# Sorting the edges and projecting the nodes in one part, taken in turn on one core

### What does this kernel compute?

```
h = jnp.maximum(_layernorm(x, axis=-1), 0.0)
x = x + _L0_gnn_ref(h, src, dst, W, al, ar, b)      # three layers
h = jnp.maximum(_layernorm(x, axis=-1), 0.0)
x = x + _L1_gnn_ref(h, src, dst, Wq, bq, Wk, bk, Wv, bv, Wo, bo)

def _gat_layer(x, W, al, ar, b, src, dst, apply_act):
    h = (x @ W).reshape(N_NODES, HEADS, HEAD_DIM)
    el = jnp.einsum('nhd,hd->nh', h, al)
    er = jnp.einsum('nhd,hd->nh', h, ar)
    e = jax.nn.leaky_relu(el[src] + er[dst], negative_slope=0.2)
    ...  # softmax over the edges of a node, weighted sum of h[src], + b, leaky_relu
```

### Which lines change?

`sort_edges` and the first `project` become one function, `sort_and_project`. VectorE's program puts blocks of the projection between the steps of the sort: after each linked step `PACE` = 1.2 blocks, ahead of each wait for TensorE `TRIP` = 5, ahead of the gathered windows `FETCH` = 12, and what is left at the end. TensorE's program is laid out to match: the sort's turns stand behind given blocks. VectorE scales and shifts x into `hidden`; ScalarE's copy of the turned block takes the relu. Products have 2 PSUM buffers in place of 4, and the sort's results share two. The sort's direct DMAs move from SyncE's queue to GpSimd's, the loops over the batches on VectorE and TensorE are unrolled, and the clear of the gathered rows moves from GpSimd in `project` to VectorE at the start of the first attention layer. `project` itself stays for the later q, k, v projection.

```diff
...
-def sort_edges(nc, k, src, dst, graphs):
+class Beside:
+
+
+    def __init__(self, one):
+        self.one, self.n, self.due, self.pace = one, 0, 0.0, 0.0
+
+    def more(self, n):
+        for _ in range(min(n, NBK - self.n)):
+            self.one(self.n)
+            self.n += 1
+
+    def step(self):
+        self.due += self.pace
+        self.more(int(self.due))
+        self.due -= int(self.due)
+
+
+TRIP = 5
+FETCH = 12
+PACE = 1.2
+RP = 4
+
+
+def sort_and_project(nc, k, src, dst, graphs, x, table):
...
-        p_there, p_back = s.ps("p_there", [P, 512]), s.ps("p_back", [P, 512])
-        p_count, p_flags = s.ps("p_count", [P, 512]), s.ps("p_flags", [P, 512])
-        p_local, p_index = s.ps("p_local", [P, 512]), s.ps("p_index", [P, 512])
-        p_next = s.ps("p_next", [P, 512])
+        p_cross = [s.ps(f"p_cross{i}", [P, 512]) for i in range(2)]
+        p_there, p_back = p_cross
+        p_count = p_flags = p_cross[0]
...
+            def load(a, last=False):
+                sp.wait_ge(hid, a.i * BATCH)
+                load_nodes(sp, x, xin[:, a.s], a.i, x_loaded[a.s], last)
+
+            def store(a):
+                sp.wait_ge(taken, (a.i + 1) * BATCH + 1)
+                sp.dma_start(table[bass.ds(a.i * (BATCH * P), BATCH * P), :].rearrange("(b p) f -> p b f", p=P),
+                             rows_out[:, a.q]).then_inc(table_stored[a.q], 16)
+
...
+            pool.wait_ge(counted, 10)
+            pool.wait_ge(sorted_, 1)
+            for g, graph in enumerate(graphs):
+                pool.dma_start(graph.edges[0:2 * P, :].rearrange("(p r) c -> p (r c)", r=2), pair[0][:, g, :]).then_inc(listed, 16)
+                pool.dma_start(graph.edges[2 * P:2 * P + 2, :], none[0:2, 0:P]).then_inc(listed, 16)
...
-            ch = Chain(dve, chain)
+            def normalise(n):
+                i, b = n // BATCH, n % BATCH
+                if b == 0:
+                    dve.wait_ge(scaled, i + 1)
+
+                dve.wait_ge(hid_turned, n)
+                dve.tensor_scalar(hidden[:, n % RP, :], xin[:, i % RP, b, :], rstd[:, i % RP, b:b + 1], move[:, i % RP, b:b + 1],
+                                  ALU.mult, ALU.add).then_inc(hid, 1)
+
+            def statistics(n):
+                i, b = n // BATCH, n % BATCH
+                if b == 0:
+                    dve.wait_ge(x_loaded[i % RP], (i // RP + 1) * 32)
+                dve.bn_stats(stats[:, i % RP, b, :], xin[:, i % RP, b, :]).then_inc(stats_ready, 1)
+
+            def variance(i):
+                dve.wait_ge(stats_ready, (i + 1) * BATCH + i)
+
+                dve.sem_inc(passed, 1)
+                for b in range(BATCH):
+                    last = dve.bn_aggr(mv[:, i % RP, b, :], stats[:, i % RP, b, :])
+                last.then_inc(stats_ready, 1)
+                dve.wait_ge(stats_ready, (i + 1) * (BATCH + 1))
+                dve.tensor_scalar(rstd[:, i % RP], mv[:, i % RP, :, 1], EPS, None, ALU.add).then_inc(variances, 1)
+
+            def scale(i):
+                dve.wait_ge(roots, i + 1)
+                dve.reciprocal(rstd[:, i % RP], rstd[:, i % RP]).then_inc(inverted, 1)
+                dve.wait_ge(inverted, i + 1)
+                dve.scalar_tensor_tensor(out=move[:, i % RP], in0=mv[:, i % RP, :, 0], scalar=-1.0, in1=rstd[:, i % RP],
+                                         op0=ALU.mult, op1=ALU.mult).then_inc(scaled, 1)
+
+            def block_of_nodes(n):
+                if n + 3 < NBK:
+                    normalise(n + 3)
+                if n % BATCH == 1 and n // BATCH + 1 < NBATCH:
+                    scale(n // BATCH + 1)
+                if n + 2 * BATCH < NBK:
+                    statistics(n + 2 * BATCH)
+                if n % BATCH == BATCH - 1 and n // BATCH + 2 < NBATCH:
+                    variance(n // BATCH + 2)
+
+            beside = Beside(block_of_nodes)
+
+            class Steps(Chain):
+                def link(self, ins):
+                    at = self.done(ins)
+                    beside.step()
+                    self.eng.wait_ge(self.sem, at)
+
+            ch = Steps(dve, chain)
...
+            dve.sem_inc(hid, (RP - 1) * BATCH)
+            for i in range(2):
+                for b in range(BATCH):
+                    statistics(i * BATCH + b)
+                variance(i)
+            scale(0)
+            for n in range(3):
+                normalise(n)
+            beside.pace = PACE
...
                 dve.sem_inc(ready_there, 1)
+                there_at[level] = beside.n + 1
+                beside.more(TRIP)
                 dve.wait_ge(there, level)
...
+            count_at.append(beside.n + 1)
+            beside.more(TRIP + 2)
...
+            beside.more(FETCH)
             dve.wait_ge(fetched, fetched_before + 16 * n * 2)
...
+            flags_at.append(beside.n + 1)
+            beside.more(TRIP)
+            dve.wait_ge(flags_summed, 1)
+            ch.link(dve.tensor_copy(flags[:], p_flags[:, 0:FLAGS]))
...
-            ch.link(dve.tensor_copy(flags[:], p_flags[:, 0:FLAGS]))
+                for j in range(3):
+                    t = g * 3 + j
+                    from_p = p_cross[t % 2][:, 0:NBK]
+                    beside.more(TRIP if t == 0 else 1)
+                    dve.wait_ge(dealt_turned, t + 1)
...
+            beside.more(NBK)
...
+            def rectify(a, b):
+                n, r = a.i * BATCH + b, (a.h * BATCH + b) % RP
+                act.wait_ge(hid_turned, n + RP)
+
+                act.wait_ge(multiplied, n)
+                nc.scalar.activation(hidden_t[:, r].rearrange("p c n -> p (c n)"), p_turned[r][:, 0:F], ACT.Relu).then_inc(hid_copied, 1)
+
+            def take(a, b):
+                n, r = a.n(b)
+                act.wait_ge(multiplied, n + RP)
+                if b == 0:
+                    act.wait_ge(table_stored[a.q], a.pairs * 16)
+                nc.scalar.copy(rows_out[:, a.q, b, :], p_product[r][:, 0:ROW])
+                nc.scalar.copy(k.er[:, bass.ds(n * (2 * HEADS), 2 * HEADS)], p_product[r][:, ROW:WCOLS]).then_inc(taken, 1)
+
...
+            def turn_hidden(n):
+                pe.wait_ge(hid, n + (1 + (RP - 1) * BATCH))
+
+                pe.wait_ge(hid_copied, n)
+                for c in range(2):
+                    last = nc.tensor.transpose(p_turned[n % RP][:, c * P:(c + 1) * P], hidden[:, n % RP, c * P:(c + 1) * P],
+                                               k.ident[:])
+                last.then_inc(hid_turned, 1)
+
+            def multiply(n):
+                pe.wait_ge(hid_copied, n + RP)
+
+                pe.wait_ge(taken, n)
+                for c in range(2):
+                    last = nc.tensor.matmul(p_product[n % 2][:, 0:WCOLS], hidden_t[:, n % RP, c, :], k.w_gat[:, 0, c, :],
+                                            start=(c == 0), stop=(c == 1))
+                last.then_inc(multiplied, 1)
+
...
+            pe.sem_inc(hid_turned, RP - 1)
+            pe.sem_inc(multiplied, RP - 1)
+            for n in range(2):
+                turn_hidden(n)
+            for n in range(NBK):
+                if n + 2 < NBK:
+                    turn_hidden(n + 2)
+                multiply(n)
+                for level in range(1, 8):
+                    if n == there_at[level]:
+                        turn_there(level)
+                    if n == back_at[level]:
+                        turn_again(level)
+                if n == count_at[0]:
+                    count_rows()
+                if n == flags_at[0]:
+                    sum_flags()
+                for t in range(3 * NG):
+                    if n == dealt_at[t]:
+                        turn_dealt(t)
...
                 for h in range(RG):
+                    sp.wait_ge(averaged, (h + 1) * BATCH)
                     load_own(Batch(0, h))
...
-                dve.sem_inc(averaged, AHEAD)
+                for h in range(RG):
+                    if layer == 0:
+                        dve.memset(rows[:, h], 0.0).then_inc(rows_clear, 1)
+                        dve.wait_ge(rows_clear, h + 1)
+                    dve.sem_inc(averaged, BATCH)
                 for h in range(RG):
...
-        if er is not None:
-            @block.gpsimd
-            def _(pool):
-                pool.memset(k.rows[:], 0.0).then_inc(cleared, 1)
-                pool.wait_ge(cleared, 1)
...
-        sort_edges(nc, k, src, dst, (by_dst, by_src))
+        sort_and_project(nc, k, src, dst, (by_dst, by_src), x, tables[0])
         k.rows = s.sb("rows", [P, RG * BATCH * 2 * ROW])
-        project(nc, k, "first", x, [(tables[0], ROW, k.w_gat[:, 0], WCOLS, None)], k.er)
```

More of the change, by code:

```diff
@@ L195, in sort_edges @@
         step = s.sb("step", [P, 8, NG * BC], I32)
[L196 to L199, removed]
+        word, word_sign = (lower[:, :, i * P:(i + 1) * P].bitcast(I32) for i in range(2))
+        local, index = (window[:, :, i * P:(i + 1) * P].rearrange("p (g i) c -> p g i c", g=NG) for i in (1, 2))
         beyond = s.sb("beyond", [P, NG * BC])
```

(154 more changed lines are left out.)

### What does the profiler show before the change?

One profiled execution on the slowest core, in us unless ns is written; L12 is line 12 of the kernel. 1 busy time (PEld: TensorE's weight loads), 2 busy tenths in 40 slices (PEclk: granted clock), 3 DMA queues, 4 the chain that ended last, 5 costly groups with the idle time before them and its releaser, 6 DMA issues. The chain is left out here.

```text
span 5670.2 us, 110294 instructions
## 1 busy us (share of the span) xinstructions
PE 5069.1 (89%) x24194; PEld 3575.3 (63%) x24194; DVE 4747.4 (84%) x14478; ACT 2058.8 (36%) x6836; POOL 1701.6 (30%) x1603
## 2 busy tenths in 40 slices
PE   0189989999999999997998979999999979999999
PEld 0056667777777777775666645555555546666676
DVE  7667759999988999996888877777777779999998
ACT  0067755555554555551111112222222222222222
POOL 0100015444425444435555520000000033443342
PEclk9999989999999999998999989999999989999999
DMA  0056655554535554546877864555555467777775
GB/s 19 10 190 210 211 170 155 161 159 154 160 121 159 161 159 154 160 139 196 245 238 239 245 189 160 180 183 176 171 175 183 164 218 242 253 250 249 247 248 181
DMA packets 927974, 1032.28 MB, mean 182 GB/s; under 512 B 77344, under 2 KB 845256, under 8 KB 927824
## 3 DMA queue, kind: packets, MB, share of 16 engines
q1 hardware_dynamic: 839504, 898.82, 48.7%
q0 software_dynamic: 88320, 131.95, 7.9%
HBM read 743.14 MB, written 418.35 MB: 205 GB/s over the span
## 5 line engine op out<-in xcount | busy, mean ns | idle before, releaser
L853 POOL DMA_INDIRECT kept_rows<-table,gat_place x784 | 812.4, 1036 | 1393.1 <-DVE gat_mean L934 643.6
L1659 PE MATMUL qkv_product<-w_qkv,qkv_hidden_t 128*128 128x256 f32 (+1 forms) x3136 | 1081.5, 488 | 0.0
L1728 POOL DMA_INDIRECT kept_rows<-kv_table,dot_place x392 | 424.4, 1083 | 1852.3 <-DVE dot_place L1800 1254.3
L1045 PE MATMUL gat_p_next<-kept_w_gat,gat_mean_t 128*128 128x280 f32 x3136 | 881.6, 404 | 0.0
L1659 PEld LDWEIGHTS qkv_product<-w_qkv,qkv_hidden_t 128*128 128x128 f32 x3136 | 566.0, 190 | 232.3 <-issue 188.5
L1045 PEld LDWEIGHTS gat_p_next<-kept_w_gat,gat_mean_t 128*128 128x128 f32 x3136 | 577.2, 190 | 151.5 <-DVE gat_mean_t L941 41.2
L1544 DVE TENSOR_TENSOR qkv_rows<-qkv_product,b_qkv_row 128x256 f32<-128x256 f32 (+1 forms) x784 | 399.9, 552 | 275.2 <-PE qkv_product L1659 272.6
L1184 POOL DMA_INDIRECT kept_rows<-table,gat_place x392 | 428.3, 1093 | 377.7 <-DVE gat_x_rows L1270 180.1
L1027 PE MATMUL gat_p_sum<-kept_rows,gat_onehot 128*128 128x264 f32 x1568 | 504.5, 404 | 20.6 <-DVE kept_rows L918 3.1
L1110 ACT COPY gat_out_rows<-gat_p_next 128x264 f32<-128x264 f32 x784 | 297.4, 379 | 603.8 <-PE gat_p_next L1045 603.0
L1101 ACT ACTIVATE gat_mean_t<-gat_p_mean,kept_b_col 128x128 f32<-128x128 f32 x1568 | 496.0, 373 | 52.1 <-PE gat_p_mean L1036 45.5
(11 more groups left out here) (255 smaller groups left out, 9643.5 us busy)
## 6 DMA issues: line engine op xcount, KB each, us to landing
kept_rows<-table SPq DMA_DIRECT2D x168, 896.0 KB, 5.3
table<-gat_out_rows SPq DMA_DIRECT2D x112, 924.0 KB, 4.3
kv_table<-qkv_rows SPq DMA_DIRECT2D x56, 1792.0 KB, 9.4
table<-first_rows SPq DMA_DIRECT2D x56, 924.0 KB, 4.2
q_table<-qkv_rows SPq DMA_DIRECT2D x56, 924.0 KB, 4.3
dot_q_rows<-q_table SPq DMA_DIRECT2D x56, 924.0 KB
x<-gat_x_rows SPq DMA_DIRECT2D x56, 896.0 KB, 5.0
dot_own_v<-kv_table SPq DMA_DIRECT2D x56, 896.0 KB, 9.7
```

Of the source, the lines that this page charges most:

```text
L853: pool.indirect_dma_start(rows[:, a.s, b, 0, :], None, table_in, bass.IndirectOffsetOnAxis(place[:, a.s, b:b + 1], 0), bounds_check=N - 1, ...
L1045: last = nc.tensor.matmul(p_next[q][:, 0:WCOLS], mean_t[:, ring(a, b), c, :], k.w_gat[:, layer + 1, c, :], start=(c == 0), stop=(c == 1))
L1659: last = nc.tensor.matmul(product[m][out][:, 0:cols], hidden_t[:, r, c, :], w[:, c, :], start=(c == 0), stop=(c == 1))
L1728: pool.indirect_dma_start(rows[:, a.s, b, 0:KV], None, kv_table, bass.IndirectOffsetOnAxis(place[:, a.s, b:b + 1], 0), bounds_check=N - 1, ...
```

### How fast was the old version?

| | us |
|---|---|
| median of 3 runs | 5673.38 |
| lowest and highest | 5672.97, 5676.35 |
| the profiled execution's own time | 5672.27 |
| its span in the profile | 5670.2 |
| TensorE busy (PE) | 5069.1 |
| VectorE busy (DVE) | 4747.4 |
| ScalarE busy (ACT) | 2058.8 |
| GpSimd busy (POOL) | 1701.6 |

### What was predicted before the run?

Neither TensorE nor VectorE alone was to set the end: 45 us start, 510 TensorE and 60 waits make 615 in place of 800, 185 less; minus 14 for clears, 171 less. Forecast 5502 us, between 5460 and 5575.

### What happened to the run time?

The edit saved 3.7% of the run time.

| | us |
|---|---|
| before, median of 4 runs | 5673.27 (5672.97 to 5676.35) |
| after, median of 4 runs | 5461.67 (5458.22 to 5469.06) |
| ratio, 95% interval | 0.9628 [0.9611, 0.9644] |
| the profiled execution after, its span | 5457.6 |

What follows compares the result with a forecast made beforehand.

Steps and rivals of the forecast that it cites:

- the sum: End of sort and first projection together: 45 + 510 + 60 = 615 us in place of 800, 185 us less.
- the one forecast: Sort and first projection: blocks run between the sort's steps, so TensorE works while VectorE sorts; 185 us less before the clears.
- a block takes TensorE 1.26 us: First projection: TensorE is busy 373 of 375 us, a block takes 200/159 = 1.26 us, 392 take 493 us.
- 45 us of start: Start of the joined sort and projection: the work was counted from about 45 us on.
- 510 of TensorE: Joined sort and projection: TensorE's work, 493 us for 392 blocks and 17 from the sort.
- 60 of waits: Joined sort and projection: TensorE and VectorE wait for each other and for the sort's gather, put at 60 us.
- VectorE's price: Joined part: scale and shift 0.30 us, a block about 0.77 us, 392 blocks 300 us, with 184 of sort 485 us.
- The clears: Ahead of the first gathers: clearing the gathered rows, now on VectorE, adds up to 14 us.
- The rival, gaps in TensorE's work that keep its clock at half: Projection blocks at 2.5 us, 392 ending near 1030 us, kernel about 5900 us; a slower kernel was given 0.05.

Runs made afterwards that it cites:

- the turns alone: Changed kernel, blocks still between the sort's steps, but ScalarE's relu ahead of the turn and VectorE's copy behind it, as before; 5514.77 us, 0.9720 of the kernel before.

### Why was the prediction right in kind and short by 40 us?

Predicted were 5502 us (5460 to 5575), measured 5462: in the range, but 1.7 us above its lower bound, and single runs came as low as 5458. That it is inside is partly luck, since two errors of the sum pull against each other (below).

**The main cause is the one forecast: TensorE's work on the blocks now runs during the sort.** With the blocks put between the steps of the sort, and the work on a block dealt out to the engines as before, the first attention sums start 190.8 us sooner; with all of the change but the turns, 25.8 us sooner; with all of it, 209.0 us. The gain measured is 211.6 us.

**The step that failed is "a block takes TensorE 1.26 us".** The prediction took it for TensorE's own work, read from a row in which TensorE was busy for 373 of 375 us. The 1.26 us were a ring of dependences: product, ScalarE's take of it (0.38 + 0.18 us), the relu that stands behind it in ScalarE's program (0.61 us, for a later block), the turn of that block, the next product. With the relu issued one block sooner and all else as before, a block took 200/172 = 1.163 us and the kernel 5641.0 us, where the kernel before, measured beside it, took 5675.9. TensorE's busy share was full either way and couldn't show the wait; the weight loads' busy time could: 139 of 200 us before, 160 of 200 without the wait. The Trainium skill ("Trainium Kernel Development and Optimization", Performance Expectations) says that matmul busy time is a bad measure of how near a kernel is to the roofline, and names the busy share of the weight loads as a better one. These two stretches agree: 99.5% against 100% by the first measure, 69% against 80% by the second.

**So the swap is a second, smaller cause.** The prediction priced it only as VectorE's work, 0.30 us for the scale and shift in place of 0.42 for the copy. It also takes ScalarE's relu out of that ring, since the turn now waits for VectorE's scale and shift. Alone it brings the start of the sums forward by 33.5 us; on top of the turns, by 18.2 us. There TensorE waits for VectorE in its place: the weight loads for the turns stood 62.0 us, from 64 to 583 us, until a block's scale and shift had come. Over 250 to 450 us a block took 200/165 = 1.21 us with turns and swap, and 200/157 = 1.27 us with the turns alone.

**The sum, term by term.** Forecast for the end of the part: 45 us of start, 510 of TensorE, 60 of waits, 615. Measured: the first block is turned at 64 us, and the last product ends at 582.7. If the 1.163 us of the kernel with the relu sooner are taken for TensorE's own step, 392 blocks make 456 us; the sort's turns and other products make 13.5 by the sum of their durations, and 49 us are left for waits. The start was 19 us too early, TensorE's work 41 us too long, the waits 11 us too long. The part ended at 806.2 us before, not 800, which adds 6 us to the gain.

**VectorE's price was low by the row and about right in effect.** Forecast were 0.30 us for the scale and shift, by an operation with constants; with two operands per partition the trace has 404 ns, while operations of that width with constants took 273 to 294 ns, in the sort before and after. But independent instructions overlap on VectorE. In the changed kernel, start and duration:

```profile
439.86 0.41 DVE L343 TENSOR_SCALAR order_hidden<-order_xin,order_rstd,order_move 128x256 f32<-128x256 f32 x1
440.18 0.42 DVE L350 BATCH_NORM_STATS2 order_stats<-order_xin 128x6 f32<-128x256 f32 x1
440.52 0.40 DVE L343 TENSOR_SCALAR order_hidden<-order_xin,order_rstd,order_move 128x256 f32<-128x256 f32 x1
440.83 0.42 DVE L350 BATCH_NORM_STATS2 order_stats<-order_xin 128x6 f32<-128x256 f32 x1
```

They start 0.31 to 0.34 us apart. From 64 to 580 us VectorE's groups add up to 573 us of durations in 472 us of busy time (485 were forecast); in the sort before, where each step waits for the last, it was 197 us in 184.

**The clears cost what was said.** Forecast were up to 14 us; the way from the last product to the first sum is 14.5 us longer, and the four clears with the waits between them fill 15.4 us of that way.

**The rival, gaps in TensorE's work that keep its clock at half, did not come.** The granted TensorE clock was 1.00 (the level of 2.4 GHz) from 60 to 480 us, while the engine was busy for over 90% of the time, and 0.87 from 480 to 530 us, around the gather, where it was busy for 39 of 50. That gaps by themselves bring the half clock the rows do not show: before, from 143 to 285 us, the granted clock was 1.00 with TensorE busy for 14 of 142 us.

### What carries over to other kernels?

Two parts that lean on different engines can be run beside each other by dealing independent pieces of the one between the dependent steps of the other, and on VectorE instructions that do not wait for each other overlapped here (0.31 to 0.34 us apart, 0.40 to 0.42 us long). Before a step of a pipeline is called an engine's work, follow one turn of it in the trace: where a weight load waits for another engine at each turn, the order of issue may be the bound, and issuing one step sooner may be worth as much as moving work. When one part is changed, measure the start of the next part too, since the total can be blurred by parts whose source did not change.

### What did the runs show of the hardware that was not expected?

Where a loop's code lies can cost time. With scale and shift on VectorE and the relu in ScalarE's copy, and nothing put between the steps of the sort, VectorE's program was 52 instructions shorter ahead of the first attention layer, and VectorE stood for 3.4 us at each of 12 turns of that layer's loop (41.0 us in place of 1.9), and the kernel took 5733.9 us. With 16 one-column clears put in ahead, which move the loop's code by 16 instructions (not back to its old place), the stall was 1.9 us again, and the kernel took 5672.6 us. The Trainium skill ("Runtime: NRT & Kernel Launch", Instruction fetch mechanics) says that a taken branch whose target lies outside the window of code that the engine holds has to wait for a fetch of it. A stall at the loop's head would fit; that it is such a fetch, and why 16 instructions more end it, no run here shows.
